# One ring of 16 chunks, one TensorE loop and additions by pairs, in a streamed float32 product with row sums

## The diff under test

The ring becomes one tensor of 16 chunks, gone through six times: five turns in transfers of 6, 6 and 4 chunks, the last in transfers of 6, 2, 2, 2, 1, 1, 1 and 1. The last chunks have no buffers of their own any more. TensorE's body is a loop of six turns over fixed groups of chunks; ScalarE waits for each transfer and counts up one semaphore for each group that it covers. The wait of TensorE for GpSimd inside a tile is gone. VectorE and GpSimd add two chunks in one instruction, into two running sums, but for the last four chunks, which are added one by one. VectorE's share goes from 180 to 176 of every 256 columns. ScalarE copies VectorE's second running sum to SBUF, and TensorE sums both totals, the second ahead of the near half.

```diff
-SLOTS = 4
-BODY_SIZE = 8
-SIZES = [8] * 8 + [4] * 6
-TAIL = [2, 2, 2, 1, 1]
+RING = 16
+TURNS = 6
+SPLIT = [6, 6, 4]
+LAST_SPLIT = [6, 2, 2, 2, 1, 1, 1, 1]
...
+    GROUP = [6, 2, 2, 2, 1, 1, 1, 1]
...
+        def added_count(turn, place):
+            singles = sum(c for c in LAST_SPLIT if c == 1) if turn == TURNS - 1 else 0
+            paired = min(place, RING - singles)
+            return (RING * turn + paired + 1) // 2 + place - paired
+
+        def multiplied_count(turn, place):
+            return len(GROUP) * turn + sum(first < place for first in GROUP_FIRST)
...
+        def pair(c):
+            return ring[:, c:c + 2, 0:BATCH].rearrange("p c (q w) -> p c q w", w=QUARTER)
...
+            for n, (turn, first, size) in enumerate(tiles):
+                if turn:
+                    sp.wait_ge(multiplied, multiplied_count(turn - 1, first + size))
+                    sp.wait_ge(dve_added, added_count(turn - 1, first + size))
+                    sp.wait_ge(pool_added, added_count(turn - 1, first + size))
+                tile_landed, _ = landing(n)
+                sp.dma_start(ring[:, first:first + size, :].rearrange("p c w -> p (c w)"), source(body[n])
+                             ).then_inc(tile_landed, 16)
...
-                    if 0 < n and 0 < c and SIZES[n] == BODY_SIZE:
-
-                        pe.wait_ge(pool_added, added_count(n - 1) + c)
...
+            with pe.Fori(0, TURNS, 1) as turn:
+                for k, size in enumerate(GROUP):
+                    pe.wait_ge(ready[k], turn + 1)
+                    for c in range(GROUP_FIRST[k], GROUP_FIRST[k] + size):
+                        mm = multiply(ring, c)
+                    mm.then_inc(multiplied, 1)
+            pe.wait_ge(ones_ready, 1)
+            pe.wait_ge(pool_added, PAIRED)
+            pe.wait_ge(second_copied, 1)
+            sum_rows(total[:, 1, :], first=True)
             pe.wait_ge(near_landed, 16)
             multiply_quarters(near_x, 0)
...
+            mm = sum_rows(total[:, 0, :], last=True)
...
+            def add_pair(c):
+                nonlocal done
+                dve.wait_ge(dve_added, done)
+                nc.vector.tensor_tensor(both, both, pair(c)[:, :, :, 0:SHARE], ALU.add
+                                        ).then_inc(dve_added, 1)
+                done += 1
...
+            for n, (_, first, size) in enumerate(tiles):
+                act.wait_ge(*landing(n))
+                for k, at in enumerate(GROUP_FIRST):
+                    if first <= at < first + size:
+                        act.sem_inc(ready[k], 1)
+            act.wait_ge(dve_added, PAIRED)
+            nc.scalar.copy(quarters(total[:, 1, :])[:, :, 0:SHARE], quarters(run_sum[:, 1, :])[:, :, 0:SHARE]
+                           ).then_inc(second_copied, 1)
```

More of the change, by code:

```diff
@@ L12, with body_tiles @@
 FIRST_ROWS = BUCKETS % P
-SLOTS = 4
-BODY_SIZE = 8
-SIZES = [8] * 8 + [4] * 6
-BODY = len(SIZES)
-TAIL = [2, 2, 2, 1, 1]
+RING = 16
+TURNS = 6
+SPLIT = [6, 6, 4]
+LAST_SPLIT = [6, 2, 2, 2, 1, 1, 1, 1]
+def body_tiles():
+    tiles = []
+    for turn in range(TURNS):
+        first = 0
+        for c in LAST_SPLIT if turn == TURNS - 1 else SPLIT:
+            tiles.append((turn, first, c))
+            first += c
+    return tiles
 def layout():
@@ L29, in layout @@
     add("head", 1, FIRST_ROWS, WIDTH)
-    for c in SIZES:
+    for _, _, c in body_tiles():
         add("body", c, P, c * WIDTH)
-    for c in TAIL:
-        add("tail", c, P, c * WIDTH)
     add("near", 1, P, HALF + DIM)
@@ L50, in rec_kernel @@
     BLOCKS = BATCH // P
-    SHARE = 180
+    SHARE = 176
     parts, _ = layout()
@@ L54, in rec_kernel @@
     body = [p for p in parts if p[0] == "body"]
-    tail = [p for p in parts if p[0] == "tail"]
+    tiles = body_tiles()
+    GROUP = [6, 2, 2, 2, 1, 1, 1, 1]
+    GROUP_FIRST = [sum(GROUP[:k]) for k in range(len(GROUP))]
     ctx = ExitStack()
@@ L66, in sem @@
             return ctx.enter_context(nc.semaphore(name))
-        ring = [sb(f"ring{j}", [P, BODY_SIZE, WIDTH]) for j in range(SLOTS)]
+        ring = sb("ring", [P, RING, WIDTH])
         head_x = sb("head_x", [P, 1, WIDTH])
-        tail_x = [sb(f"tail_x{i}", [P, c, WIDTH]) for i, c in enumerate(TAIL)]
         near_x = sb("near_x", [P, HALF + DIM])
         far_x = sb("far_x", [P, HALF])
-        total = sb("total", [P, BATCH])
+        total = sb("total", [P, 2, BATCH])
         ones = sb("ones", [P, QUAD])
@@ L83, in rec_kernel @@
         acc = ps("acc", [P, HALF])
-        run_sum = ps("run_sum", [P, BATCH])
+        run_sum = ps("run_sum", [P, 2, BATCH])
         sum_ps = ps("sum_ps", [P, 512])[:, 0:BLOCKS * QUAD]
         flip = [ps(f"flip{f}", [P, 512])[:, 0:HALF // 2] for f in range(2)]
-        landed = [sem(f"landed{j}") for j in range(SLOTS)]
+        landed = [sem(f"landed{j}") for j in range(len(SPLIT))]
+        last_landed = [sem(f"last_landed{j}") for j in range(len(LAST_SPLIT))]
+        ready = [sem(f"ready{k}") for k in range(len(GROUP))]
         head_landed = sem("head_landed")
-        tail_landed = [sem(f"tail_landed{i}") for i in range(len(TAIL))]
         near_landed = sem("near_landed")
@@ L99, in rec_kernel @@
         factor_zeroed = sem("factor_zeroed")
+        second_copied = sem("second_copied")
         product_ready = sem("product_ready")
@@ L114, in source, with landing @@
             return packed[at:at + rows * width].rearrange("(p w) -> p w", w=width)
-        def added_count(n):
-            return sum(SIZES[:n + 1])
-        CHUNK_ADDITIONS = added_count(BODY - 1) + sum(TAIL)
-        ADDITIONS = CHUNK_ADDITIONS + 2
+        def added_count(turn, place):
[4 more added lines that the diff above has]
+            return len(GROUP) * turn + sum(first < place for first in GROUP_FIRST)
+        PAIRED = added_count(TURNS - 1, sum(c for c in LAST_SPLIT if c > 1))
+        CHUNK_ADDITIONS = added_count(TURNS - 1, RING)
+        ADDITIONS = CHUNK_ADDITIONS + 2
+        def landing(n):
+            turn = tiles[n][0]
+            if turn == TURNS - 1:
+                return last_landed[n - turn * len(SPLIT)], 16
+            return landed[n % len(SPLIT)], 16 * (turn + 1)
         def quarters(x):
             return x.rearrange("p (q w) -> p q w", w=QUARTER)
+        def pair(c):
+            return ring[:, c:c + 2, 0:BATCH].rearrange("p c (q w) -> p c q w", w=QUARTER)
         @block.sync
@@ L154, in multiply, with sum_rows @@
                 return mm
+            def sum_rows(x, first=False, last=False):
+                by_group = x.rearrange("p (h u g i) -> p g u h i", h=2, g=GROUPS, i=QUAD)
+                for g in range(GROUPS):
+                    mm = nc.tensor.matmul(sum_ps[QUAD * g:QUAD * (g + 1), :], ones[:], by_group[:, g],
+                                          start=first, stop=last)
+                return mm
             def multiply_quarters(x, q, last=False):
@@ L164, in _ @@
             multiply(head_x, 0, FIRST_ROWS, first=True)
-            for n in range(BODY):
-                pe.wait_ge(landed[n % SLOTS], 16 * (n // SLOTS + 1))
-                for c in range(SIZES[n]):
-                    if 0 < n and 0 < c and SIZES[n] == BODY_SIZE:
-                        pe.wait_ge(pool_added, added_count(n - 1) + c)
[L171 to L176, removed]
+            with pe.Fori(0, TURNS, 1) as turn:
[8 more added lines that the diff above has]
+            sum_rows(total[:, 1, :], first=True)
             pe.wait_ge(near_landed, 16)
@@ L180, in _ @@
             multiply_quarters(far_x, 1, last=True).then_inc(product_ready, 1)
-            pe.wait_ge(ones_ready, 1)
             pe.wait_ge(pool_added, ADDITIONS)
             pe.wait_ge(dve_added, ADDITIONS)
[L185 to L188, removed]
+            mm = sum_rows(total[:, 0, :], last=True)
             mm.then_inc(sums_ready, 1)
@@ L199, in _ @@
         def _(dve):
-            sums = quarters(run_sum[:])[:, :, 0:SHARE]
-            final = quarters(total[:])[:, :, 0:SHARE]
+            both = run_sum[:].rearrange("p s (q w) -> p s q w", w=QUARTER)[:, :, :, 0:SHARE]
+            sums = both[:, 0]
+            final = quarters(total[:, 0, :])[:, :, 0:SHARE]
             done = 0
@@ L210, in add @@
                 done += 1
-            dve.wait_ge(landed[0], 16)
-            nc.vector.tensor_tensor(sums, quarters(ring[0][:, 0, 0:BATCH])[:, :, 0:SHARE],
-                                    quarters(ring[0][:, 1, 0:BATCH])[:, :, 0:SHARE], ALU.add).then_inc(dve_added, 1)
+            def add_pair(c):
[4 more added lines that the diff above has]
+                done += 1
+            dve.wait_ge(*landing(0))
+            nc.vector.tensor_tensor(both, pair(0)[:, :, :, 0:SHARE], pair(2)[:, :, :, 0:SHARE],
+                                    ALU.add).then_inc(dve_added, 1)
             done = 1
@@ L217, in _ @@
             add(head_x[0:FIRST_ROWS, 0, 0:BATCH], FIRST_ROWS)
-            for n in range(BODY):
+            for n, (_, first, size) in enumerate(tiles):
```

(24 more changed lines are left out.)

## What the kernel has to compute

```python
r_inputs      # (1024, 12500) float32, uniform in 0..1
embeddings    # (12500, 64) float32

out = jnp.matmul(inputs, embeddings)
s = jnp.sum(inputs, axis=-1, keepdims=True)
out = jnp.where(s > 0, out / s, jnp.zeros_like(out))
```

## The kernel as it stood

| what | before |
|---|---|
| time, median of 3 runs (range) | 138.8 us (138.61 to 138.94) |
| the profiled execution: its own time, its span | 138.71 us, 136.9 us |
| PE / PEld / DVE / POOL / ACT busy, share of the span | 72% / 20% / 66% / 60% / 1% |
| DMA queue of the inputs: bytes, share of 16 engines | 54.53 MB, 93.8% |
| HBM read and written over the span | 399 GB/s |
| mean granted TensorE clock | 0.944 of full |
| chain that ended last, by engine | DMA 72%, DVE 15%, PE 7% |

### Its profile

How to read it: one execution, slowest core, us unless ns; L and a number is a source line. 1 busy time by engine, 2 the same in 40 slices (tenths; PEclk the granted TensorE clock), 3 DMA queues, 4 the chain that set the end, 5 groups by cost and what they waited for, 6 DMA issues and landing times.

```text
span 136.9 us, 1134 instructions
## 1 busy us (share of the span) xinstructions
PE 99.0 (72%) x408; PEld 27.4 (20%) x408; DVE 90.5 (66%) x104; ACT 1.9 (1%) x3; POOL 82.1 (60%) x106
## 2 busy tenths in 40 slices
PE   0500799794798399598399498299999586599880
PEld 0000232120132123111123011033332122132230
DVE  0000794794794398398398298299998586599973
ACT  3000000000000000000000000000000000000010
POOL 2000695693693397297297297298896476489750
PEclk9999999999779779999779999779999999999997
DMA  7897997997997998998989989999999999999802
GB/s 249 346 488 325 488 488 325 488 488 325 488 488 320 488 468 346 488 437 376 491 387 427 478 358 452 407 412 453 427 417 412 463 417 422 399 440 395 329 13 77
DMA packets 3415, 54.73 MB, mean 400 GB/s; under 512 B 382, under 2 KB 638, under 8 KB 1234
## 3 DMA queue, kind: packets, MB, share of 16 engines
q1 hardware_dynamic: 3266, 54.53, 93.8%
q10 hardware_dynamic: 144, 0.13, 0.3%
HBM read 54.40 MB, written 0.26 MB: 399 GB/s over the span
## 4 chain that ended last, share of the span: by engine, by line
DMA 72%; DVE 15%; PE 7%; SPq 2%; issue 1%; DVEq 0%
DMA ring<-in_packed_dram 56%; DMA tail_x<-in_packed_dram 16%; DVE run_sum L208 14%; PE acc L152 6%; SPq L136 1%; SPq L139 1%; PE sum_ps L187 0%; DVE total L229 0%; DVE turned L238 0%; DVE total L232 0%; SPq L130 0%; DVE result L249 0%; DVEq L58 0%; DVE inverse L241 0%; DVE factor L245 0%
## 5 line engine op out<-in xcount | busy, mean ns | idle before, releaser
L152 PE MATMUL acc<-ring 128*64 128x512 f32 x352 | 87.6, 653 | 29.1 <-DMA ring<-in_packed_dram 29.1
L208 DVE TENSOR_TENSOR run_sum<-run_sum,ring 128x720 f32<-128x720 f32 x86 | 78.8, 916 | 27.8 <-DMA ring<-in_packed_dram 25.1
L277 POOL TENSOR_TENSOR total<-total,ring 128x304 f32<-128x304 f32 x86 | 71.3, 829 | 34.5 <-DMA ring<-in_packed_dram 28.5
L152 PEld LDWEIGHTS acc<-ring 128*64 128x64 f32 x352 | 24.0, 148 | 93.4 <-DMA ring<-in_packed_dram 40.4
L213 DVE TENSOR_TENSOR run_sum<-ring 128x720 f32<-128x720 f32 x1 | 0.9, 918 | 14.5 <-DMA ring<-in_packed_dram 14.5
L282 POOL TENSOR_TENSOR total<-ring 128x304 f32<-128x304 f32 x1 | 1.5, 1545 | 13.1 <-DMA ring<-in_packed_dram 13.1
L152 PE MATMUL acc<-tail_x 128*64 128x512 f32 x32 | 7.5, 602 | 0.7 <-DMA tail_x<-in_packed_dram 0.7
L208 DVE TENSOR_TENSOR run_sum<-run_sum,tail_x 128x720 f32<-128x720 f32 x8 | 7.3, 916 | 0.7 <-DMA tail_x<-in_packed_dram 0.2
L277 POOL TENSOR_TENSOR total<-total,tail_x 128x304 f32<-128x304 f32 x8 | 6.6, 831 | 1.4 <-DMA tail_x<-in_packed_dram 0.6
L152 PE MATMUL acc<-head_x 84*64 84x512 f32 x4 | 2.0, 1084 | 4.4 <-DMA head_x<-in_packed_dram 4.4
L152 PEld LDWEIGHTS acc<-tail_x 128*64 128x64 f32 x32 | 2.0, 136 | 6.0 <-DMA tail_x<-in_packed_dram 3.4
(11 more groups left out here) (19 smaller groups left out, 4.8 us busy)
## 6 DMA issues: line engine op xcount, KB each, us to landing
ring<-in_packed_dram SPq DMA_DIRECT2D x8, 4352.0 KB, 33.1
ring<-in_packed_dram SPq DMA_DIRECT2D x6, 2176.0 KB, 17.1
tail_x<-in_packed_dram SPq DMA_DIRECT2D x3, 1088.0 KB, 20.2
tail_x<-in_packed_dram SPq DMA_DIRECT2D x2, 544.0 KB, 23.7
head_x<-in_packed_dram SPq DMA_DIRECT2D x1, 357.0 KB
near_x<-in_packed_dram SPq DMA_DIRECT2D x1, 288.0 KB, 24.4
far_x<-in_packed_dram SPq DMA_DIRECT2D x1, 256.0 KB, 24.5
out_dram<-result SPq DMA_DIRECT2D x1, 128.0 KB, 1.8
```

The source lines that it names most:

```text
L152: mm = nc.tensor.matmul(acc[DIM * h:DIM * (h + 1), :], tile[0:k, c, BATCH:WIDTH], tile[0:k, c, HALF * h:HALF * (h + 1)], start=first, stop ...
L208: nc.vector.tensor_tensor(sums[0:k], sums[0:k], quarters(x)[:, :, 0:SHARE], ALU.add).then_inc(dve_added, 1)
L277: nc.gpsimd.tensor_tensor(sums[0:k], sums[0:k], quarters(x)[:, :, SHARE:QUARTER], ALU.add).then_inc(pool_added, 1)
```

## Measured

The kernel now needs 1.1% more time.

The changed kernel takes 140.21 us (median; 140.03 to 140.74) where the kernel before takes 138.79 us. The ratio is 1.0109 with a 95% interval of 1.0078 to 1.0140: slower, by 1.4 us.

What follows compares the result with a forecast made beforehand. The prediction took the transfers to bound the kernel. Its terms, 0.2 us for extra transfers, -0.3 for VectorE and +0.1 for the copy and second sum, came to about nothing: 138.7 us, between 138.0 and 140.0.

Steps and rivals of the forecast that it cites:

- The stream stays fed by a ring of 16 chunks, and the bytes set the time: Transfers: 10 chunks (13 us) still queued when six land, refill some 7 us before empty; no gap, same bytes.
- Two more transfers of one chunk: Stretch with the small transfers, which ran at 385 GB/s: two more of them may cost 0.2 us.
- VectorE no longer late at the end, worth up to 0.3 us: End: additions by pairs keep VectorE from being late for the far half, a gain of up to 0.3 us.
- ScalarE's copy and the second sum move the last sums by 0 to 0.3 us: End: copy waits for the last single chunk, then TensorE sums the second total (0.64 us); 0 to 0.3 us later.
- TensorE keeps pace, six chunks in about 6 us: Each six-chunk burst: TensorE needs about 6 us, VectorE no more, so the refill starts before the queue empties.
- the sum for the end, -0.3 + 0.1 us: End: VectorE's gain of 0.3 us against 0.1 us for ScalarE's copy and the second sum.
- The other side: Refills: TensorE at lower clock takes up to 11 us per six chunks, 0.2 us at each of 12; slower had chance 0.31.

## Looking back

### Why the prediction was wrong

The prediction was 138.7 us, no change; the kernel took 140.21 us, 1.1% more than before.

**The main cause.** The stream ends no later than before, but two paths behind its end became longer, side by side, and each hides what shortening the other would give back. The first is TensorE's backlog. A transfer of six chunks leaves it 4.72 us without work ahead of the last turn; the granted clock falls to 0.50 of full, and three chunks take 1.71 us each instead of 0.86 (0.85 and 0.43 us between the starts of successive weight loads in the trace, two such steps for a chunk). That is 2.6 us, and it is not worked off: at full clock 16 chunks need about 14.0 us (13.74 us for 63 of their 64 recorded matmuls in a kernel whose extra matmuls kept the clock at 0.998), which from 116.09 is 130.1, already 0.7 us behind the last single chunk's landing at 129.42, so there is no slack left in this turn. TensorE ends its chunks at 132.64, 3.2 us behind that landing. The second is ScalarE, which loads its function table (1.28 us) and copies the second running sum (0.74 us) only behind the last single chunk's landing. The runs show both:

| kernel | time, us | ratio to before (95%) | from the last single chunk's landing (its first use) to the end of the last sums, profiled execution, us |
|---|---|---|---|
| before | 138.79 | | 132.92 - 129.91 = 3.0 |
| the change | 140.21 | 1.0109 (1.0078 to 1.0140) | 134.83 - 129.42 = 5.4 |
| with the table loaded early | 140.87 | 1.0129 (1.0079 to 1.0179) | 134.65 - 129.60 = 5.1 |
| with the last turn's six chunks in transfers of two | 140.05 | 1.0097 (1.0076 to 1.0117) | 134.05 - 129.53 = 4.5 |
| with both | 138.93 | 1.0025 (1.0011 to 1.0038) | 133.01 - 129.67 = 3.3 |
| large transfers, TensorE kept busy in the gap, table early | 138.87 | 1.0018 (1.0004 to 1.0032) | 132.60 - 129.26 = 3.3 |

The ratios are to the kernel before as it was measured beside each of them, with medians from 138.66 to 138.79 us. With one path mended the other holds the end (with the small transfers alone TensorE waits 1.11 us for the copy; with the early table alone the copy is done 2.0 us before TensorE is ready for it). With both mended the median is 1.3 us below that of the change, and the ratio falls from 1.0109 to 1.0025 and 1.0018. The last two rows mend the backlog in two ways, by transfers that leave no gap and by a clock kept full over the gap; the second keeps the large transfers, so the half clock is its cause. Two kernels with about twice as much extra work, 7.7 us in each turn, took 151.09 us and, with the table early, 151.03: there TensorE set the pace, and they decide nothing.

On the clock, the Trainium skill ("TensorE: Matmul & The Clock Gate", section "HAM oscillation — how this bites in real kernels") describes short bursts of matmuls between waits for transfers, each burst starting at the lower clock. The trace agrees: 0.50 granted from 116 to 120, behind the gap of 4.72 us. By that page it is the wait that matters, and the run with 3.6 us of extra matmuls in the gap bears that out.

On the table, the Trainium skill ("ScalarE: Activation LUTs", section "What ACT_TABLE_LOAD costs") gives about 1283 ns for a load, which the trace shows exactly, and, for every switch to a different set of functions, about 1380 ns more of draining. The second part doesn't show at this load, the first of the kernel: the load runs from 129.49 for 1.28 us, and the copy behind it begins at 130.79. The measurement decides.

**Point by point.**

- *The stream stays fed by a ring of 16 chunks, and the bytes set the time.* Right. The last single chunk lands at 129.42 us (129.91 before), the far half by 130.80 (131.27 before). Two more transfers of one chunk were to cost 0.2 us; no such cost is seen in the last stretch, 386 against 385 GB/s. (Of the 19 transfers before, 14 went into the ring and five into buffers of their own.)
- *VectorE no longer late at the end, worth up to 0.3 us.* The mechanism is right: its far addition starts at 130.80, as soon as the far half is seen to have landed, where before it started at 131.58, 0.31 us behind the landing at 131.27. It is worth nothing, because TensorE isn't ready for the total.
- *ScalarE's copy and the second sum move the last sums by 0 to 0.3 us.* This term failed. It took the copy to start when the last chunk lands, and left out that ScalarE's table load now stands directly ahead of that copy, behind all its waits for landings. Before, the load ran at 0.73 us, when nothing depended on it; now it runs at 129.49. With the backlog gone this path alone makes the last sums end 1.1 us later than before (134.05 against 132.92); with the load moved to the start as well they end 0.1 us later (133.01; 0.3 us counted from the last landing), the size of the term.
- *TensorE keeps pace, six chunks in about 6 us.* This step failed too, and the sum for the end, -0.3 + 0.1 us, had no term for TensorE still being at its chunks: its sums come 1.91 us later in the profile, not 0.2 us sooner. It used 1.0 us for a chunk, a mean over the kernel before, for the one burst behind which no time is left. There the six took 7.7 us (three at 1.71, three at 0.86).
- *The other side: without its pacing TensorE falls to the lower clock, and late refills starve the transfers, 141 us.* The clock did fall, to 0.50 from 116 to 120 us. The harm came elsewhere: the stream ends no later for the slow bursts of the earlier turns (129.42 against 129.91), and in the last turn there is no next landing behind which one could hide. That its 141 us lies near the measured 140.21 is luck.

**What stays open.** The remaining 0.18 and 0.25% fit the longer way from the last landing to the last sums, 3.3 us against 3.0, in which TensorE's sum of the second total (0.57 us of the chain) is new. That is read from the traces; a kernel without that sum was not tried.

### What to carry to other kernels

In a kernel bound by its transfers, look at what each engine does behind the last landing, and at the clock with which TensorE enters that stretch: a transfer size that is harmless in the middle may leave an idle gap ahead of the last burst, and a cost there is paid in full. Let the transfers get smaller well before the end, or keep TensorE at work over the gap, and give ScalarE a first instruction early so that its table load isn't found behind the last wait. Where one repair changes nothing, look for a second path of like length before giving up the reason: here the small last transfers and the early table load moved the median by -0.2 and +0.7 us alone, neither clear of the noise, and by -1.3 us together.

### What the hardware showed that I had not expected

Matmuls that write the two halves of the output partitions in turn took half as long as those that all write the same half. Extra matmuls with 64 weight columns and 512 columns of data, put at the start of each turn, left sixteen records that took 3.60 us where they wrote the halves in turn, 0.22 us each, and seventeen that took 7.30 us, in every turn behind the first, where all wrote one half, 0.43 us each, both with a granted clock of 1.00. The Trainium skill ("TensorEngine Tiling (Array Packing)", section "When to Use Tiling") has column tiling by two where the free dimension of the left operand is 64, as here; these runs agree.

The clock's column reads 1.00 for the first 30 us of the changed kernel, but the first chunks ran at half pace, 0.85 us between the weight loads of successive steps, as from 116 to 120 us at a granted 0.50. In the timeline of the changed kernel (the loads at the start of the first turn):

```profile
12.84 0.23 PEld L181 LDWEIGHTS acc<-ring 128*64 128x64 f32 x2 [0.61 <-issue]
...
13.69 0.23 PEld L181 LDWEIGHTS acc<-ring 128*64 128x64 f32 x2 [0.62 <-issue]
...
15.90 0.14 PEld L181 LDWEIGHTS acc<-ring 128*64 128x64 f32 x2 [0.29 <-issue]
...
16.33 0.14 PEld L181 LDWEIGHTS acc<-ring 128*64 128x64 f32 x2 [0.29 <-issue]
```

The steps are 0.85 us apart at first and 0.43 us from 15.9 on, with 1.00 in the column all the while. At the start of this kernel the pace of the instructions tells more of the clock than the column does.
